# A mixture-of-experts FFN: each up-projection as four products of 32 weight columns

### What is the reference?

```python
h = x @ Wm + bm
t = h.reshape(bs * L_ * H, HD)                    # HD = 32, H = 8
w = softmax(t @ expert_emb)                       # 16 experts
topw, topi = top_k(w, 2)
hmid = gelu(einsum('td,edi->tei', t, W1) + b1)    # up: 32 -> 128, all experts
eo = einsum('tei,eio->teo', hmid, W2) + b2        # down: 128 -> 32
comb = (take(eo, topi) * topw).sum(experts)
x = x + comb.reshape(bs, L_, d) @ Wo + bo
```

### What does the change do?

One call of `matmul` for an up-projection becomes four, one for each 32 of the 128 weight columns. All four read the same 512 tokens and write the quarters of the same PSUM bank; the last one signals. Waits, buffers and order stay.

```diff
                 pe.wait_ge(gelu_done.sem, gelu_done.at(HIDDEN * c + i - 3))
-                pe.matmul(ps_u[i % 4][:], w1[:, e, :], hx[:, h, :], start=True, stop=True).then_inc(u_ps.sem, 1)
+                for j in range(4):
+                    rows = slice(HD * j, HD * (j + 1))
+                    ins = pe.matmul(ps_u[i % 4][rows, :], w1[:, e, rows], hx[:, h, :], start=True, stop=True,
+                                    skip_group_check=True)
+                ins.then_inc(u_ps.sem, 1)
```

### What did one profiled run look like?

The page is one execution under the profiler, slowest core; times in us unless marked ns, Lnnn a source line. Parts: engine busy times, 40 slices in busy tenths (PEclk is TensorE's granted clock), DMA queues, the critical chain, the costliest instruction groups (busy, mean ns, idle before and its releaser), DMA issues. The chain is left out here.

```text
span 1938.0 us, 41426 instructions
## 1 busy us (share of the span) xinstructions
PE 1711.8 (88%) x11552; PEld 906.6 (47%) x11552; DVE 1382.9 (71%) x3092; ACT 1348.3 (70%) x2996; POOL 389.7 (20%) x309
## 2 busy tenths in 40 slices
PE   3899999999579999999999998389999999999997
PEld 2666666666335555666565655222322323232222
DVE  6899999898667888888888887436546364554633
ACT  2676676777545666666666664379888889888885
POOL 1112112112010000000000000133343433333333
PEclk8999999999889999999999999599999999999999
DMA  7111111111122333223332232345554645545553
GB/s 234 42 42 50 42 43 50 41 45 50 49 55 55 81 73 63 54 54 74 71 72 54 54 65 44 72 124 133 128 122 115 139 116 133 128 119 126 114 142 71
DMA packets 149139, 161.73 MB, mean 83 GB/s; under 512 B 22579, under 2 KB 97731, under 8 KB 149062
## 3 DMA queue, kind: packets, MB, share of 16 engines
q1 hardware_dynamic: 147910, 158.81, 34.6%
q10 hardware_dynamic: 1152, 2.10, 0.3%
HBM read 100.00 MB, written 18.89 MB: 61 GB/s over the span
## 5 line engine op out<-in xcount | busy, mean ns | idle before, releaser
L1619 ACT ACTIVATE p_act_out<-p_ps_u 128x512 f32<-128x512 f32 x1024 | 519.6, 611 | 72.2 <-PE p_ps_u L1710 70.9
L1497 DVE SCALAR_TENSOR_TENSOR p_pr<-p_ps_e,p_b2c,p_gb 128x512 f32<-128x512 f32 x256 | 189.1, 749 | 321.6 <-PE p_ps_e L1718 242.8
L464 ACT ACTIVATE p_prob<-p_ps_s,p_nmax 128x256 f32<-128x256 f32 x512 | 202.8, 472 | 135.8 <-DVE p_nmax L322 132.9
L1710 PE MATMUL p_ps_u<-p_hx,p_w 99*128 99x512 f16 x1024 | 279.8, 386 | 18.5 <-ACT p_act_out L1619 8.3
L1718 PE MATMUL p_ps_e<-p_act_out,p_w 128*32 128x512 f32 x2048 | 275.7, 611 | 21.4 <-DVE p_pr L1497 20.9
L986 ACT ACTIVATE p_prob<-p_ps_s,p_nmax 128x512 f32<-128x512 f32 x256 | 175.4, 685 | 157.1 <-DVE p_nmax L845 156.2
L1388 POOL TENSOR_TENSOR p_half<-p_pr 128x1024 f32<-128x1024 f32 x64 | 151.3, 2363 | 378.2 <-DVE p_pr L1497 374.1
L842 DVE TENSOR_REDUCE p_smax<-p_ps_s 128x1 f32<-128x512 f32 x256 | 175.9, 687 | 46.6 <-PE p_ps_s L1090 46.5
L1710 PEld LDWEIGHTS p_ps_u<-p_hx,p_w 99*128 99x128 f16 x1024 | 91.3, 98 | 237.6 <-ACT p_act_out L1619 161.8
L319 DVE TENSOR_REDUCE p_smax<-p_ps_s 128x2 f32<-128x512 f32 x256 | 175.0, 684 | 4.9 <-PE p_ps_s L571 4.8
L1102 PE MATMUL p_ps_t<-ident,p_prob 128*128 128x128 f32 x1024 | 156.1, 276 | 21.8 <-DVE p_prob L854 19.4
(11 more groups left out here) (181 smaller groups left out, 2845.8 us busy)
## 6 DMA issues: line engine op xcount, KB each, us to landing
p_gb<-gates_t SPq DMA_DIRECT2D x256, 256.0 KB, 5.6
p_ks<-p_kp SPq DMA_DIRECT2D x128, 256.0 KB, 3.6
qk_parts<-p_parts SPq DMA_DIRECT2D x64, 128.0 KB, 1.7
p_qs<-p_qp SPq DMA_DIRECT2D x128, 64.0 KB, 2.9
p_qs<-qk_parts SPq DMA_DIRECT2D x96, 64.0 KB, 1.9
p_ks<-qk_parts SPq DMA_DIRECT2D x192, 32.0 KB, 1.8
p_hx<-h_parts SPq DMA_DIRECT2D x192, 32.0 KB, 2.0
X<-in_x_dram SPq DMA_DIRECT2D x4, 1024.0 KB, 10.5
```

The lines of the kernel that those rows point to most:

```text
L464: nc.scalar.activation(prob[:, u % 2, qt, hh, :], ps_s[qt][:, hh * S:(hh + 1) * S], ACT.Exp, scale=S_SCALE, bias=nmax[:, u % 2, qt, hh:hh + 1]
L1497: nc.vector.scalar_tensor_tensor(pr[:, h % 2, g, :], ps_e[n % 2][:], b2c[:, g:g + 1], gb[:, h % 2, g, :], ALU.add, ALU.mult).then_inc(pr_r ...
L1619: nc.scalar.activation(act_out[:, i % 8, :], ps_u[i % 4][:], ACT.Gelu, scale=1.0 / (H_SCALE * W_SCALE)).then_inc(gelu_done.sem, 1)
L1710: pe.matmul(ps_u[i % 4][:], w1[:, e, :], hx[:, h, :], start=True, stop=True).then_inc(u_ps.sem, 1)
```

### What were the times without the change?

| | before |
|---|---|
| median of 3 runs | 1941.54 us (1941.03 to 1945.84) |
| span of the profiled execution | 1938.0 us |
| TensorE matmul busy | 1711.8 us (88%), 11552 instructions |
| TensorE weight load busy | 906.6 us (47%), 11552 instructions |
| VectorE busy | 1382.9 us (71%) |
| ScalarE busy | 1348.3 us (70%) |
| GpSimd busy | 389.7 us (20%) |
| FFN, 1500 to 1600 us: matmul, VectorE, ScalarE busy | 93.41, 49.55, 87.17 us |
| granted clock of TensorE in that stretch | 1.00 |

### Faster or slower?

New time over old: 1.0053, so slower.

With the quarters the kernel takes 1953.99 us (1951.21 to 1955.49, 4 runs) beside 1943.69 us for the kernel before on the same chip: a ratio of 1.0053, 95% interval 1.0038 to 1.0069. The profiled execution has a span of 1953.5 us where the one before had 1938.0.

What follows compares the result with a forecast made beforehand. TensorE was taken to bound FFN groups with a piece, ScalarE the others. Saving 0.09 us in at most 160 groups gave 14 us, about 12 after VectorE's selection chain holds some: 1929 us, range 1912 to 1958.

Steps and rivals of the forecast that it cites:

- The quarters of one up run side by side: FFN up-projections on TensorE: if float16 quarters overlap as the downs do, four ups stream in 0.85 us as before.
- One handover of 0.11 us is saved in each group with a piece of other work: FFN, ups to downs: the 128-to-32-column handover goes; 0.02 us returns as skew, leaving 0.09 us in at most 160 groups.
- quarters that queue: FFN ups: float16 quarters don't overlap, sixteen products take 3.4 us instead of 0.96, kernel about 2560 us; slower overall 0.24.
- pairs of load and product that can't be issued every 53 ns: FFN ups, milder rival: at 65 ns each group with a piece grows 0.1 us, to about 1955 us; slower overall 0.24.
- Groups without a piece gain nothing, since ScalarE sets them: FFN groups without a piece: TensorE needs 1.96 us, ScalarE's GELUs 2.02, so the change gains nothing there.
- Twelve loads and twelve products more in each group cost nothing beyond their issue: TensorE in each FFN group: the added loads and products leave streaming at 0.85 us if quarters run side by side.

### Why was the prediction wrong?

The forecast was 1929 us, faster; the kernel took 1954 us, a ratio of 1.0053 (1.0038 to 1.0069) to the kernel before. The main cause: with the quarters the body of TensorE's loop grows from 1108 to 1876 recorded instructions and no longer stays loaded. At each of the five jumps back TensorE stands for 2.7 to 3.2 us until instructions arrive, 14.6 us in all, and the rest of the kernel pays little of it back: in the traces the five jumps take 99.2 us instead of 80.8 and the rest of the loop 4.9 us less, 13.4 us of the 15.5 between the two profiled executions.

- **The quarters of one up run side by side.** Right. 4096 quarters keep TensorE busy for 302.6 us, 0.074 us each, and sixteen of them take 0.87 us from their first start to the first start of the downs. The forecast's two ways to a slower kernel, quarters that queue or pairs of load and product that can't be issued every 53 ns, did not occur within a stretch: 0.87 us for sixteen pairs is 54 ns each. That the time lies inside the stated range of 1912 to 1958 us, beside the 1955 us of pairs that take 65 ns, is luck. The Trainium skill (TensorE: Matmul & The Clock Gate, Measured speedup vs the span model) has three column tiles at 2.38 times the speed of one after the other; the trace agrees that such tiles overlap, for float16 as for float32.
- **One handover of 0.11 us is saved in each group with a piece of other work.** This is the term that was mis-sized: it is 0.02 us. The forecast priced it at 0.09 us net in up to 160 groups. It saw that the ups no longer change shape before the downs, but it took the step from a piece to the ups for a change of shape in both kernels. A piece and a whole up both have 128 columns, so the change there is new: with whole ups, piece to ups is 0.54 us and ups to downs 0.96; with quarters 0.63 and 0.88, both measured in one kernel that has both kinds of group; downs to piece is 0.99 and 0.96. In a cycle of piece (128 columns), ups and downs (32) there are two changes of shape either way. The group goes from 2.49 to 2.47 us. The Trainium skill (TensorEngine Tiling (Array Packing), Key Properties) says that a change of tiling mode drains TensorE; the 0.09 us that moves with the boundary of the shape agrees.
- **Groups without a piece gain nothing, since ScalarE sets them.** In net nearly so: from the first up of group 4 to that of group 31 a chunk takes 70.7 us before and 70.0 after, 0.7 us less with both kinds of group, where the forecast's 12 us over eight chunks are 1.5 each. In a group without a piece the ups do come sooner, 1.73 us after those of the group before instead of 1.96, but the next group then waits, 4.03 instead of 3.81 us (groups 15 to 17). The six stretches between the jumps shrank by 4.9 us in all, and part of that is only gates that have already come by the time a late TensorE needs them. With quarters in every second group and the loop still loaded, the kernel came to 0.9995 (0.9982 to 1.0008) of the time before.
- **Twelve loads and twelve products more in each group cost nothing beyond their issue.** This step failed, and it decides the sign. They were priced where they run, not where they are kept. Before, the queue that loads TensorE's instructions is silent from 1440 to 1835 us; after, it carries 41 packets. At each jump back TensorE then stands for about 3 us. One packet moves in each of these gaps, and the first product follows 1.6 to 1.8 us after its end. With each of them the clock granted to TensorE fell to 0.50 for 3 to 7 us, where before it stays at 1.00. With two chunks in each trip, whole ups and not one product changed, the same gap appears (2.90 and 2.88 us at its two jumps) and the kernel takes 1.0017 times as long.
- **The loss doesn't go by quarters.** None of it with quarters in every second group (body of 1492 recorded instructions, nothing loaded in the loop, 0.9995), 1.0178 with quarters in three groups of four (1684, 38 packets, two gaps at each jump, 28.7 us in all), 1.0053 with all (1876, 41 packets, one gap). It sets in between 1492 and 1684 instructions.
- **The jump is not all of it.** Written out without a loop, the kernel with quarters has no gap and still takes 1952.6 us, and the one with whole ups goes from 1946.0 to 1951.8. Both load instructions all along (31 and 18 packets between 1440 and 1835 us), and in that stretch the downs wait longer for the gates of a new chunk: 18.8 and 11.7 us against 7.8. In the kernel with quarters and a loop, the store of the gates lands after 7.4 us instead of 5.7. Over all eight kernels the small loads of the ups' inputs (32 KB) land after 2.0 to 2.1 us in the three that load nothing between 1440 and 1835 us, and after 2.7 to 4.6 us in the five that do. That instruction packets and the other transfers get in each other's way fits all of these, but no run separates it from other effects of a TensorE that comes late; it stays open. Three quarters of the change lose more than the whole because a second packet is waited for at each jump; why it comes too late there and not with all quarters stays open.

### What carries over to other kernels?

A change that multiplies instructions inside a loop has to be priced twice: where they run, and by whether the body still stays loaded. The instruction queue in the middle of the loop tells: silent before and busy after went with a gap at every jump here, and idle time of TensorE put down to "issue" right behind the jump confirms it. Where a tile shape is changed to save a handover, count the changes of shape around the whole cycle of the engine, not only at the seam that goes away.

### What did the runs show of the hardware?

- TensorE's loop body of 1492 recorded instructions stays loaded over the trips, one of 1684 does not: no packets against 38 between 1440 and 1835 us.
- In the Trainium skill (Trainium Architecture — The Big Picture, The software stack) an instruction has 64 bytes. An estimate from that: the 1744 instructions recorded for a chunk of the written-out quarters are 112 KB, and that trace has 0.51 MB in 395 us, or 112 KB in a chunk of 87.1 us. In the loop 1876 instructions would be 120 KB, and the trace has 147 KB in a trip of 86.7 us; three packets follow within 7 us around the jump (at 1509.4, 1512.3 and 1515.8 us).
- A body that is loaded anew costs 2.7 to 3.3 us at the jump back, much the same for whole and for quartered ups, and in one program a second gap of 1.2 to 3.9 us soon after it. In all 17 such gaps of three kernels TensorE goes on 1.2 to 1.9 us after the end of an instruction packet.
- Writing the loop out is no cure: the jump gap goes and the kernel before becomes slower by 0.28% (0.15 to 0.40).
- Met waits behind one another needn't be as many instructions: six became three.
- In the cycle of piece, ups and downs about 0.09 us moves with the change between 128 and 32 columns: piece to ups goes from 0.54 to 0.63 us, ups to downs from 0.96 to 0.88.
